# The first batch in smaller pieces: half chunks, a norm by halves of the tokens, expert units ordered by token half, and a new order on every engine

### What does this kernel compute?

```python
x = x + conv(_ln_c(x))            # x: (4, 128, 32, 256); _ln_c normalizes over the 128 channels
t = _to_tokens(x)                 # (B, T*F, C)
t = t + ffn(_ln_t(t))             # _ln_t normalizes each token over C
# conv: xm = mean over T; q = xm @ Wq.T + bq; k = xm @ Wk.T; 8 heads
#   w = softmax(q k^T * scale) over channels; wv = w @ v (v: the normalized x)
#   y = wv * sigmoid(relu(mean(wv) @ W1.T) @ W2.T)
# ffn: w = softmax(mean_b(x) @ Wr + br)          # 8 experts; needs all four batches
#   h = relu(bn(x @ W1[e])); h = relu(bn(h @ W2[e])); y = sum_e w[e] * (h @ Wo[e] + bo[e])
```

### What was edited?

- The last chunk of each batch is loaded and treated in two pieces of four heads (`PIECES`); for the second piece of batch 0 VectorE does the Newton step and `pick` instead of GpSimd.
- The second norm of batch 0 is made in two halves of the tokens (`NORMS`).
- Units are numbered by halves of the tokens: all experts of half 0, then all of half 1. The loads of the routing weights and the order of the output follow.
- The sums of both members of a pair are made in one step for a chunk (or piece).
- The table is loaded in two parts: 32 columns behind chunk 0, the rest behind chunk 3. W2 is loaded ahead of the first batch's own data, no longer behind chunk 6.
- `busy` matmuls multiply zeros, and start when the zeros are set rather than when the table has come.
- The sum over W1 goes from VectorE to ScalarE; some scale factors are folded into other operations, and two Newton steps have three operations in place of four.
- `PLAN` has new places for all steps (84 `busy` steps in place of 109; left out below but for some).

```diff
+PIECES = tuple((k, heads) for k in range(NCH) for heads in (((0, HEADS // 2), (HEADS // 2, HEADS)) if k == CPB - 1 else ((0, HEADS),)))
+ADDED = ((0, 0), (2, 0), (0, 1), (2, 1), (1, 0), (3, 0), (1, 1), (3, 1))
+ON_VECTOR = PIECES_OF[CPB - 1] - 1
+NORMS = tuple((b, tiles) for b in range(B) for tiles in (((0, TQ // 2), (TQ // 2, TQ)) if b == 0 else ((0, TQ),)))
...
-            return u // UPB, u % UPB // HALVES, u % HALVES
+            return u // UPB, u % E, u % UPB // E
...
+        def newton_short(eng, link, v, y, t, out_, signal):
+            link(eng.tensor_tensor(t, y, y, ALU.mult))
+            link(eng.scalar_tensor_tensor(t, v, -0.5, t, ALU.mult, ALU.mult))
+            eng.scalar_tensor_tensor(out_, t, 1.5, y, ALU.add, ALU.mult).then_inc(signal, 1)
...
-                    sp.dma_start(ring[:, k % RING], x_pos[k]).then_inc(x_loaded[k % RING], 16)
+                    for at, heads in PIECES:
+                        if at == k:
+                            part = slice(heads[0] * C * PAIR, heads[1] * C * PAIR)
+                            sp.dma_start(ring[:, k % RING, part], x_pos[k][:, part]).then_inc(x_signal(k, heads), 16)
...
                 load_chunk(0)
-                sp.dma_start(table[:], table_in).then_inc(table_loaded, 16)
+                sp.dma_start(table[:, 0:HD], table_in[:, 0:HD]).then_inc(column_loaded, 16)
                 load_chunk(1)
                 load_chunk(2)
                 load_chunk(3)
+                sp.dma_start(table[:, HD:], table_in[:, HD:]).then_inc(table_loaded, 16)
...
                     if k == 4:
+                        sp.dma_start(w_T[W2][:], w_T_ins[W2]).then_inc(w_T_loaded[W2], 16)
                         load_chan(0)
                         load_own(0)
-                    if k == 6:
-                        sp.dma_start(w_T[W2][:], w_T_ins[W2]).then_inc(w_T_loaded[W2], 16)
...
-                sp.dma_start(w_buf[:, 0], route_rows[0].unsqueeze(0).to_broadcast([P, N])).then_inc(route_loaded[0], 16)
-                sp.wait_ge(attn_ready, B)
-                sp.dma_start(route_T[:], route_rows[:]).then_inc(route_T_loaded, 16)
-                for e in range(1, E):
-                    sp.dma_start(w_buf[:, e], route_rows[e].unsqueeze(0).to_broadcast([P, N])).then_inc(route_loaded[e], 16)
+                for j in range(HALVES):
+                    for e in range(E):
+                        sp.dma_start(w_buf[:, e, columns(j)], route_rows[e, columns(j)].unsqueeze(0).to_broadcast([P, BANK])
+                                     ).then_inc(route_loaded[j][e], 16)
+                        if e == 0 and j == 0:
+                            sp.wait_ge(attn_ready, B)
+                            sp.dma_start(route_T[:], route_rows[:]).then_inc(route_T_loaded, 16)
...
-                        for h in range(HEADS):
-                            quad = (h % 4) * HD
-                            mm = pe.matmul(ws_ps[quad:quad + HD, h // 4], pick[:, k % 2, h, j], chunk_view(k)[:, h, :, j],
-                                           start=(q == 0 and j == 0 and h < 4), stop=(q == CPB - 1 and j == PAIR - 1 and h >= HEADS - 4))
-                        if j == PAIR - 1:
-                            mm.then_inc(chunk_used, 1)
+                        for j in range(PAIR):
+                            for h in range(*heads):
+                                quad = (h % 4) * HD
+                                mm = pe.matmul(ws_ps[quad:quad + HD, h // 4], pick[:, b % 2, h, j], chunk_view(k)[:, h, :, j],
+                                               start=(q == 0 and j == 0 and h < 4),
+                                               stop=(q == CPB - 1 and j == PAIR - 1 and h >= HEADS - 4))
+                        mm.then_inc(piece_used, 1)
...
                         if b == 0:
-                            pe.wait_ge(table_loaded, 16)
-                            pe.wait_ge(wr_centred_ready, 1)
-                        pe.matmul(ps[:, 2, 0:P], ident, ident, start=True, stop=True)
+                            pe.wait_ge(zeroed, 1)
+                        pe.matmul(ps[:, 2, 0:P], zeros[:], zeros[:], start=True, stop=True)
...
+                    if s == "newton":
+                        k, heads = PIECES[ON_VECTOR]
+                        n = (heads[1] - heads[0]) * PAIR
+                        heads = slice(*heads)
+                        own = rstd[:, k // CPB, k % CPB, heads]
+                        dve.wait_ge(guess_ready, ON_VECTOR + 1)
+                        newton_short(dve, link, var[:, ON_VECTOR % 2, heads], guess[:, ON_VECTOR % 2, heads],
+                                     newton_vector[:, heads], own, rstd_vector_ready)
+                        dve.wait_ge(rstd_vector_ready, 1)
+                        dve.wait_ge(column_loaded, 16)
+                        dve.wait_ge(piece_used, ON_VECTOR - 1)
+                        dve.tensor_tensor(pick[:, ON_VECTOR % 2, heads].rearrange("p h j f -> p (h j) f"),
+                                          own.rearrange("p h j -> p (h j)").unsqueeze(2).to_broadcast([P, n, HD]),
+                                          column_of.unsqueeze(1).to_broadcast([P, n, HD]), ALU.mult).then_inc(pick_vector_ready, 1)
```

More of the change, by code:

```diff
@@ L45 @@
 STATS_PARTS = 4
-ADDED = tuple((b, j) for b in (0, 2, 1, 3) for j in range(HALVES))
+PIECES = tuple((k, heads) for k in range(NCH) for heads in (((0, HEADS // 2), (HEADS // 2, HEADS)) if k == CPB - 1 else ((0, HEADS),)))
+PIECES_OF = tuple(sum(1 for k, _ in PIECES if k <= last) for last in range(NCH))
+ADDED = ((0, 0), (2, 0), (0, 1), (2, 1), (1, 0), (3, 0), (1, 1), (3, 1))
+SUMMED = (0, 2, 1, 3)
+ON_VECTOR = PIECES_OF[CPB - 1] - 1
+NORMS = tuple((b, tiles) for b in range(B) for tiles in (((0, TQ // 2), (TQ // 2, TQ)) if b == 0 else ((0, TQ),)))
+NORMS_OF = tuple(sum(1 for b, _ in NORMS if b <= last) for last in range(B))
 FIRST_OVER = STORE - 8
-TABLE = {"ident": P, "column_of": HD, "centre": P, "prm": 5 * 2 * E, "bq": FH, "se1": R, "wr": HD, "br": E, "se2": C}
+TABLE = {"column_of": HD, "ident": P, "centre": P, "prm": 5 * 2 * E, "bq": FH, "se1": R, "wr": HD, "br": E, "se2": C}
 TABLE_AT = dict(zip(TABLE, np.cumsum([0] + list(TABLE.values())).tolist()))
@@ L93 @@
[L93 to L105, removed]
@@ L153 @@
-    "stored_low_even": (25, 28, 34, 37, 40, 43, 46, 52, 55, 58, 60, 70, 71, 72, 73, 74),
-    "add_bo": (27, 29, 30, 54),
+    "busy": (0, 1, 2, 3, 4, 5, 6, 7, 8, 9, 10, 11, 12, 13, 14, 15, 16, 17, 18, 19, 20, 21, 22, 23, 24, 25, 26, 28, 29,
+        30, 31, 32, 33, 34, 35, 36, 38, 39, 40, 41, 43, 44, 45, 46, 48, 49, 52, 53, 54, 55, 59, 60, 62, 63, 64, 66,
+        67, 68, 69, 70, 71, 72, 73, 74, 75, 77, 79, 80, 81, 83, 84, 86, 87, 93, 94, 95, 96, 97, 98, 99, 100, 103, 104,
+        105),
+    "sum": (27, 37, 47, 50, 51, 92, 115, 119, 124, 135, 136, 150, 161, 165, 166, 172, 182),
@@ new lines @@
+    "wr_mean": (42,),
+    "proj": (56, 127, 162, 184),
+    "key_rows": (57, 129, 163, 194),
+    "scores": (58, 130, 164, 188),
+    "weights_T": (61, 65, 82, 90),
+    "se1": (76, 137, 171, 199),
+    "se2": (78, 138, 173, 200),
+    "attn_T": (85, 141, 176, 203),
+    "values": (88, 89, 143, 144, 177, 179, 205, 208),
+    "x1_T": (91, 102, 146, 149, 181, 183, 211, 212),
+    "xn_T": (101, 111, 155, 156, 186, 189, 219, 220),
[3 rows of a table added]
+    "logits": (107, 158, 190, 214),
+    "logits_T": (109, 160, 192, 216),
[3 rows of a table added]
@@ new lines @@
+    "route_T": (221,),
+    "bo_rows": (234,),
+    "layer3_stored": (238, 245, 246, 251, 255, 256, 261, 281, 282, 285, 286, 289, 290, 293, 294, 299, 300, 303, 305,
+        309, 313, 314, 318, 319, 323, 324, 332, 333, 337, 338, 345, 346),
+    "layer3": (None,) * 32 + (239, 240, 241, 242, 247, 248, 258, 260, 265, 266, 271, 272, 277, 278, 287, 288, 297,
+        298, 307, 308, 316, 317, 326, 329, 340, 341, 342, 349, 352, 353, 354, 355),
+    "stats": (0, 1, 2, 3, 5, 6, 7, 8, 10, 11, 12, 13, 15, 16, 18, 19, 26, 27, 30, 31, 40, 42, 45, 48, 52, 55, 56, 59,
+        62, 64, 65, 66, 69, 70, 72, 73, 76, 78, 79, 82, 84, 88, 90, 97, 99, 106, 107, 109, 111, 112, 114, 116, 117,
+        121, 122, 123, 126, 127, 129, 130, 140, 141, 143, 144),
@@ new lines @@
+    "var": (4, 9, 14, 17, 22, 33, 51, 60, 67, 74, 83, 98, 110, 118, 124, 132, 145),
+    "prm_var": (20,),
+    "wr_centre": (21,),
+    "newton": (23,),
+    "centre": (24, 77, 120, 149),
+    "k_copy": (25, 81, 125, 153),
+    "top": (28, 29, 86, 87, 128, 133, 155, 156),
+    "gate_sum": (32, 34, 89, 91, 131, 136, 161, 162),
+    "se_in": (35, 92, 137, 163),
+    "se_relu": (36, 93, 139, 165),
+    "low_weights": (37, 38, 41, 44),
+    "gate": (39, 96, 142, 166),
+    "x1": (43, 47, 101, 102, 147, 148, 169, 171),
@@ new lines @@
+    "norm_t": (46, 50, 105, 150, 173),
+    "xn_low": (49, 58, 113, 115, 154, 157, 179, 180),
[3 rows of a table added]
+    "logits_add": (54, 119, 158, 175),
+    "route_shift": (176,),
+    "route_share": (177,),
```

(169 more changed lines are left out.)

149 lines of the change are left out of this document (47 added, 102 removed), and 31 rows, old and new, of the table PLAN.

### What does the profiler show before the change?

How to read it: one execution, slowest core, us unless ns; L and a number is a source line. 1 busy time by engine, 2 the same in 40 slices (tenths; PEclk the granted TensorE clock), 3 DMA queues, 4 the chain that set the end, 5 groups by cost and what they waited for, 6 DMA issues and landing times.

```text
span 259.6 us, 5006 instructions; the slowest of 8 cores (253.4 to 259.6 us)
## 1 busy us (share of the span) xinstructions
PE 233.8 (90%) x1677; PEld 182.0 (70%) x1677; DVE 207.6 (80%) x536; ACT 148.1 (57%) x352; POOL 118.7 (46%) x171
## 2 busy tenths in 40 slices
PE   0399999999998988989989897999999898999994
PEld 0399999797867655858867464678787575777873
DVE  0586299999998999996696865479977899999695
ACT  1110554755685775663995884557756476456750
POOL 2164202352412207402203201799999997991420
PEclk9999999999999999997999999799999999999999
DMA  6999995095963500900200006930000011100004
GB/s 169 291 294 340 249 339 229 13 309 172 310 207 131 162 0 4 326 1 3 81 3 1 0 6 192 314 148 0 0 3 1 0 52 72 43 0 0 0 3 162
DMA packets 6609, 30.04 MB, mean 116 GB/s; under 512 B 744, under 2 KB 816, under 8 KB 4536
## 3 DMA queue, kind: packets, MB, share of 16 engines
q1 hardware_dynamic: 6584, 29.72, 35.3%
HBM read 27.58 MB, written 2.13 MB: 114 GB/s over the span
## 4 chain that ended last, share of the span: by engine, by line
PE 63%; DVE 16%; ACT 7%; DMA 7%; issue 5%; SPq 0%; DVEq 0%; ACTq 0%
PE ps L792 11%; PE ps L689 5%; PE ps L625 5%; PE ps L603 4%; PE ps L628 4%; PE ps L626 4%; PE ps L606 3%; PE ps L604 3%; DMA route_T<-route_rows 3%; DVE ps L1089 3%; PE ps L701 3%; DMA ring<-x_pos 3%; DVE h_lo L1077 3%; PE ps L658 2%; DVE h_lo L1096 2%
## 5 line engine op out<-in xcount | busy, mean ns | idle before, releaser
L953 DVE BATCH_NORM_STATS2 bn<-ring 128x6 f32<-128x256 f32 x128 | 45.0, 410 | 12.2 <-DMA ring<-x_pos 12.1
L578 POOL TENSOR_TENSOR h<-h,w_buf 128x512 f32<-128x512 f32 x32 | 44.6, 1420 | 12.0 <-DMA w_buf<-route_rows 12.0
L887 ACT ACTIVATE h_hi<-ps 128x512 fp32r<-128x512 f32 x64 | 38.1, 598 | 20.1 <-PE ps L628 10.1
L1077 DVE SCALAR_TENSOR_TENSOR h_lo<-ps,h_hi 128x512 fp32r<-128x512 f32 x64 | 43.3, 683 | 7.7 <-ACT h_hi L887 7.5
L458 POOL TENSOR_TENSOR newton<-var,guess 128x16 f32<-128x16 f32 x16 | 3.5, 222 | 62.0 <-ACT guess L807 61.8
L792 PE MATMUL ps<-table_sb 128*128 128x128 f32 x218 | 29.2, 292 | 1.4 <-DVE wr_centred L945 1.4
L625 PE MATMUL ps<-h_hi,w_hi 128*128 128x512 f32 x64 | 27.9, 436 | 2.7 <-ACT h L895 2.4
L895 ACT ACTIVATE h<-ps,prm 128x512 f32<-128x512 f32 x32 | 22.0, 689 | 13.7 <-PE ps L628 13.6
L792 PEld LDWEIGHTS ps<-table_sb 128*128 128x128 f32 x218 | 27.3, 204 | 2.7 <-issue 2.6
L603 PE MATMUL ps<-xn_hi,w_hi 128*128 128x512 f32 x64 | 27.9, 436 | 0.8 <-DVE h_lo L1077 0.7
L906 ACT ACTIVATE h_hi<-ps 128x512 fp32r<-128x512 f32 x32 | 19.1, 598 | 16.2 <-DVE ps L1089 13.4
(11 more groups left out here) (140 smaller groups left out, 462.2 us busy)
## 6 DMA issues: line engine op xcount, KB each, us to landing
ring<-x_pos SPq DMA_DIRECT2D x16, 1024.0 KB, 7.6
w_buf<-route_rows SPq DMA_DIRECT2D x8, 512.0 KB, 11.2
x<-x_chan SPq DMA_DIRECT2D x4, 512.0 KB, 9.3
x_own<-x_own_in SPq DMA_DIRECT2D x4, 512.0 KB, 11.2
out<-x SPq DMA_DIRECT2D x8, 256.0 KB, 2.0
w_T_sb<-w_T SPq DMA_DIRECT2D x2, 512.0 KB, 16.5
wqk_sb<-wqk_T SPq DMA_DIRECT2D x1, 512.0 KB, 18.2
wo_raw<-wo SPq DMA_DIRECT2D x1, 512.0 KB, 3.5
```

What stands on the lines that cost most here:

```text
L578: pool.tensor_tensor(h2[b][:], h2[b][:], w_buf[:, e, columns(j)], ALU.mult).then_inc(stored_weighed, 1)
L887: act.activation(h1_hi[:, b % 2], z, ACT.Relu).then_inc(h1_hi_ready, 1)
L953: op = dve.bn_stats(bn6[:, k % 2, h], chunk_view(k)[:, h].rearrange("p c j -> p (c j)"))
L1077: dve.scalar_tensor_tensor(h1_lo[:, b % 2], ps[:, bank1(b)], 0.0, h1_hi[:, b % 2].bitcast(F32), ALU.max, ALU.subtract).then_inc(h1_lo_read ...
```

### How long did it take before?

| what | before |
|---|---|
| time, median of 3 runs | 259.49 us (258.95 to 260.46) |
| profiled execution, its own time | 261.52 us |
| its span on the slowest core (core 1) | 259.6 us |
| spans of the 8 cores | 253.4 to 259.6 us |
| busy share PE / DVE / ACT / POOL | 90% / 80% / 57% / 46% |
| granted TensorE clock, mean of the cores | 0.987 to 0.999 |

### Did it help?

Faster: a run takes 3.1% less time than it did.

| what | before | after |
|---|---|---|
| time, median | 259.98 us (4 runs, 258.95 to 260.52) | 251.30 us (4 runs, 250.87 to 251.94) |
| ratio to before, 95% interval | | 0.9686 [0.9645, 0.9726] |
| span on the slowest core | 259.6 us (core 1) | 249.5 us (core 7) |
| spans of the 8 cores | 253.4 to 259.6 us | 246.7 to 249.5 us |
| busy share PE / DVE / ACT / POOL | 90% / 80% / 57% / 46% | 92% / 83% / 59% / 48% |

The account below looks back on a forecast made before the run. A serial first-batch chain bounds the start, nearly full VectorE the later part. Gains of 5.5 and 2.5 us, less 1.5, put the first expert matmul near 51 us; 5 us carried from 259.5 gives 254.5 us, range 249.5 to 259.5.

Parts of the forecast that it names:

- That the first batch's chain sets the start: Up to the first expert matmul: a serial chain through the first batch sets its start, 57.19 us before, near 51 expected.
- Sums: First batch's chunk sums: with halves and the table behind the chunks, complete at 24 to 25 us, not 30.35; gain 5.5 us.
- Second norm: Second norm in halves: first half goes ahead early (1.9 us) and its normalization has half the tiles; 2.5 us together.
- ScalarE's new sum of the weights: Ahead of the first expert matmul: weights must still arrive and ScalarE also sums them, which may take 1.5 us back.
- How much reaches the end: From the first expert matmul to the end: of 6 us earlier start, 5 carried through, as VectorE's early idle time shrinks.
- The rival: VectorE's full stretch: expert units wait more for each other, losing 7 us, end 261.5 us; slower by over 0.5%: 0.14.

### Why was the prediction right?

**The main cause.** The expert layers start 9.0 us earlier on the slowest cores, 9.6 in the medians, and what stands behind that start takes nearly as long as before: 201 to 203 us on the slowest core in every kernel run. With 40 filling steps put into the changed kernel, so that its first expert matmul came as late as before (56.99 us, before 56.94), it took 260.5 us, ratio to before 1.0013 [0.9987, 1.0039]: the whole gain was gone. The other way round, the kernel before with 23 of its 109 filling steps taken out of the first batch started its expert layers 3.7 us earlier and took 256.5 us in place of 260.1. The start itself came earlier in two stretches: the first batch's sums were done 5.2 us earlier, and from the first product of the values to the first expert matmul it took 7.9 us in place of 12.3; between the two nothing changed (14.3 us).

**That the first batch's chain sets the start: right.** The forecast read that the last sum of the first batch stood behind 24 filling matmuls, and that the second norm waited for both halves.

- Sums: 5.5 us were forecast, and they were done 5.2 us earlier in the medians of the cores (29.2 and 24.0 us). The size is right, partly by luck, since two parts of it missed in opposite ways: on the slowest core the last statistics ended at 20.7 us rather than 22.5, but the second half's `pick` came 4.0 us behind them and not about 1, and both halves were summed together, from 24.64 to 25.78. The forecast laid the gain on the half chunk, the table and the filling together. The filling carries most: taking out 22 of the 24 that stood ahead of the last sum in the kernel before brought its sums 3.1 us forward. Most of the other 2 us is by the traces filling too, though no run took it out: before, the first sum began 1.5 to 1.9 us after its `pick` was ready, behind filling matmuls; in the changed kernel it begins at once. The half chunk did nothing that can be measured in the time (251.34 us with the chunk whole, 251.30 as changed), nor did the table's place (251.0 with it back behind chunk 0). The changed kernel's trace shows why: on all eight cores TensorE goes without a gap from the first sum to the last, with filling matmuls between them, and the third chunk's `pick` was ready 0.3 to 2.2 us before its sum began. An earlier last chunk finds that order still in front of it. Undoing both at once, or taking this filling out, was not tried.
- Second norm: 2.5 us were forecast, and the stretch from the values to the first expert matmul became 4.4 us shorter. The halves are worth 2.9 of them: with the norm whole that stretch took 10.8 us at the full clock, up to 11.8 on cores whose clock fell, and the kernel took 254.9 us in place of 251.3. It is the one part of the change that, undone alone, shows in the time. The other 1.5 us were undone in no run. The order of TensorE has one chunk's sum of the next batch and 20 filling matmuls fewer in that stretch, and work of the next batch on VectorE and GpSimd has moved behind it; which of these it was stays open.
- ScalarE's new sum of the weights: up to 1.5 us back were allowed for. No loss of this size shows: from the sums to the values, where ScalarE scales the weights, it took 14.3 us before and after. But fewer filling matmuls stand there now, which can hide a loss, and the sum was not undone, so its own price stays open.

**How much reaches the end: right in its share, too small in size, and only half right in its reason.** The forecast was 254.5 us (249.5 to 259.5), and 251.3 lies near its fast end. 5 of 6 us were to be carried through; 8.2 of 9.6 were, in the medians of the cores. So the term that was mis-sized is the start, 6 us forecast and 9.6 measured (4.4 for 2.5 in the stretch of the norm, and nothing for the 1.5 given back); the share that was carried, five sixths, was nearly right. The reason given was that VectorE is the full engine and its early idle time shrinks by about 5 us. On the slowest cores its idle time ahead of the first expert matmul shrank by 3.2 us (19.4 to 16.2), and behind it by 6.3 (32.7 to 26.4): the start came earlier also because 5.8 us of VectorE's work moved behind it, and the new order took that work up there in about the same time.

**The rival**, the forecast's strongest way to the other side, was that the new order is less dense in the full stretch and loses 7 us. With equal starts (55.4 and 55.8 us in the medians of the cores) the changed kernel with 40 filling steps added took as long as the kernel before within its interval. In the medians of the cores it took 1.9 us longer behind the start (201.6 and 199.6 us), about a quarter of what the rival asked, and did 5 us more of VectorE's work there. So neither the new order nor the order of the units by token halves shows a gain of its own behind the start, and the rival's loss is small.

The Trainium skill, "Perfetto Trace Analysis", section "DMA Optimizations", says that splitting transfers into smaller chunks may allow some to start sooner, and that the whole may be done sooner if the DMA engines are generally idle. The transfers of the last chunk were split here and the time did not change, 251.30 us against 251.34 whole. The condition is not met: from 9.6 to 13.7 us the share of the DMA engines was 0.97, from 22 to 26 us 0.96. And by the trace the sums behind these transfers waited for TensorE's own order.

### What carries over to other kernels?

Where one chain opens a long stretch whose order is fixed, undo and delay that chain: if the end follows one for one, the chain is what to shorten. Filling matmuls stand in the queue like real ones; when the data comes early, they are what the real matmul waits for, so count them against the time at which the data is ready, and recount when anything ahead of them moves: the changed kernel still has 16 of them ahead of a sum whose `pick` was ready up to 2.2 us before. Splitting a step into halves pays where its consumer needs only half (the norm, 2.9 us) and not where the consumer's own queue is late (the chunk, nothing measurable).

### What did the runs show that was not expected?

Filling from the first microsecond did not keep the clock. Busy time by stretch of the changed kernel's slowest core (PE, PEld, DVE, ACT, POOL with their counts, then the granted clock, DMA share, GB/s):

```profile
1.00:9.60 8.60, 8.60 (x54) 8.41 (x54) 1.74 (x6) 1.01 (x1) 1.43 (x6) 1.00 0.84 229
9.60:13.70 4.10, 0.00 (x1) 0.00 (x0) 2.87 (x10) 0.43 (x2) 1.91 (x5) 0.88 0.97 317
13.70:15.70 2.00, 1.95 (x33) 1.44 (x33) 1.89 (x8) 0.43 (x2) 0.22 (x2) 0.50 1.04 369
...
22.00:26.00 4.00, 4.00 (x79) 3.35 (x79) 1.52 (x7) 2.87 (x18) 2.35 (x10) 1.00 0.96 335
```

The filling ran out at 9.6 us and TensorE stood idle for 4.1 us until the first `pick`; the granted clock then was 0.50, the lower level of 1.2 GHz, while the first sums and the next filling ran. The same 32 matmuls took 1.94 us at 13.75 and 1.12 us at 19.68, when the clock was back. From the start of the first sum to the end of the last, which TensorE runs through without a gap, it took 10.9 us on five cores and 11.7 to 12.0 us on the three that were granted 0.50 for longest (over 5 us of it, the others under 4). So the longer stretch at the lower level goes with about 1 us on this chain; a kernel without the drop was not run. The filling of zeros brought the clock back to 1.00 all the same. The Trainium skill, "TensorE: Matmul & The Clock Gate", Part 1, gives 1.2 GHz as the state after idling and 2.4 GHz when busy; this trace agrees, with 0.50 behind the idle 4.1 us and 1.00 later.
